# Attention on eight cores: value matmuls one step later, unit-end work spread over steps, and GpSimd takes loads, weight sums and the normalization

**Profiler page.** How to read it: one execution, slowest core, us unless ns; L and a number is a source line. 1 busy time by engine, 2 the same in 40 slices (tenths; PEclk the granted TensorE clock), 3 DMA queues, 4 the chain that set the end, 5 groups by cost and what they waited for, 6 DMA issues and landing times.

```text
span 5246.6 us, 66925 instructions; the slowest of 8 cores (5220.8 to 5246.6 us)
## 1 busy us (share of the span) xinstructions
PE 4376.3 (83%) x20340; PEld 1944.0 (37%) x20340; DVE 2737.8 (52%) x4447; ACT 2033.7 (39%) x2711; POOL 624.7 (12%) x608
## 2 busy tenths in 40 slices
PE   5876676767876887588885889998999989999897
PEld 2332333323332333233332334443444434444443
DVE  2455656757775785477787754226032252322341
ACT  5454636637755777366664441110011110111100
POOL 1234000000000000012221002111021110111100
PEclk8997888889997998799998999999999999999998
DMA  8675454353335333599996993222232213322132
GB/s 283 180 221 178 129 165 125 93 164 121 107 100 187 103 110 96 184 305 290 300 304 201 275 307 109 77 77 78 87 129 77 77 57 109 129 77 77 65 101 85
DMA packets 246316, 778.44 MB, mean 148 GB/s; under 512 B 27969, under 2 KB 79313, under 8 KB 236498
## 3 DMA queue, kind: packets, MB, share of 16 engines
q1 hardware_dynamic: 159346, 463.71, 28.1%
q10 hardware_dynamic: 59904, 218.13, 13.7%
q0 software_dynamic: 26720, 92.31, 4.8%
HBM read 673.37 MB, written 100.66 MB: 148 GB/s over the span
## 4 chain that ended last, share of the span: by engine, by line
PE 36%; DMA 10%; DVE 5%; issue 5%; ACT 1%; POOL 1%; DVEq 0%; SPq 0%; ACTq 0%; POOLq 0%
PE psG L945 13%; PE psU L953 13%; PE psD L989 10%; DMA wgu_tern<-wgu 3%; DMA h<-w_down 1%; DMA stg<-w_up 1%; DVE wgu L1115 1%; DMA h<-w_up 1%; DMA stg<-w_down 1%; ACT sgn L1009 1%; DVE wdq L1115 1%; POOL ssum L1059 1%; DVE h L1243 1%; DMA stg<-w_gate 1%; DMA h<-w_gate 1%
## 5 line engine op out<-in xcount | busy, mean ns | idle before, releaser
L945 PE MATMUL psG<-xqTb,wgu 128*128 128x512 bf16 x4096 | 948.4, 386 | 93.7 <-DVE gtr L1199 78.5
L989 PE MATMUL psD<-wdq,h 128*128 128x512 fp8e4 x4096 | 926.1, 386 | 74.6 <-DVE h L1243 43.8
L953 PE MATMUL psU<-xqTb,wgu 128*128 128x512 bf16 x4096 | 925.7, 379 | 7.2 <-DVE h L1207 7.2
L714 DVE TENSOR_REDUCE mtp<-psA 128x1 f32<-128x512 f32 (+3 forms) x1280 | 729.6, 607 | 246.3 <-PE psA L511 145.6
L637 ACT ACTIVATE pT<-psS 128x1024 bf16<-128x1024 f32 (+3 forms) x640 | 556.0, 893 | 263.4 <-PE psS L531 96.6
L945 PEld LDWEIGHTS psG<-xqTb,wgu 128*128 128x128 fp8e4 x4096 | 402.3, 99 | 607.5 <-issue 149.9
L989 PEld LDWEIGHTS psD<-wdq,h 128*128 128x128 bf16 x4096 | 402.6, 99 | 602.4 <-issue 149.6
L1026 ACT ACTIVATE gtr<-gtr 128x512 f32<-128x512 f32 x256 | 161.0, 629 | 1141.7 <-DVE gtr L1199 1141.5
L953 PEld LDWEIGHTS psU<-xqTb,wgu 128*128 128x128 fp8e4 x4096 | 397.8, 98 | 499.4 <-issue 25.6
L1059 POOL TENSOR_TENSOR ssum<-ssum,sqc 128x512 f32<-128x512 f32 x252 | 337.1, 1338 | 1435.9 <-ACT sqc L1017 1435.1
L148 ACT ACTIVATE pp_stg<-pp_stg 128x1024 f32<-128x1024 f32 x384 | 403.5, 1051 | 261.0 <-DMA pp_stg<-w_gate 140.0
(11 more groups left out here) (163 smaller groups left out, 3992.5 us busy)
## 6 DMA issues: line engine op xcount, KB each, us to landing
wgu<-wgu_tern SPq DMA_DIRECT2D x192, 512.0 KB, 3.3
pp_stg<-w_gate ACTq DMA_DIRECT2D x128, 512.0 KB, 4.9
pp_stg<-w_up ACTq DMA_DIRECT2D x128, 512.0 KB, 3.9
pp_stg<-w_down ACTq DMA_DIRECT2D x128, 512.0 KB, 3.9
wdq<-wd_tern SPq DMA_DIRECT2D x96, 512.0 KB, 3.3
h<-w_down SPq DMA_DIRECT2D x68, 512.0 KB, 11.0
wgu_tern<-wgu POOLq DMA_DIRECT2D x64, 512.0 KB, 8.2
stg<-w_gate SPq DMA_DIRECT2D x62, 512.0 KB, 8.0
```

Of the source, the lines that this page charges most:

```text
L714: vector.tensor_reduce(mtp[u % 2][:, col:col + 1], psA[a % 2][:, 0:w], AX.X, OP.max).then_inc(a_ev, 1)
L945: t = tensor.matmul(psG[i % 2][:], wgu[i % 3][:, kc * 128:(kc + 1) * 128], xqv[:, kc], start=(kc == 0), stop=(kc == 15))
L953: t = tensor.matmul(psU[i % 2][:], wgu[i % 3][:, D + kc * 128:D + (kc + 1) * 128], xqv[:, kc], start=(kc == 0), stop=(kc == 15))
L989: t = tensor.matmul(psD[m][:], h2q(ht)[:, m * 128:(m + 1) * 128], wdq[J % 2][:, hh * 512:(hh + 1) * 512], start=(ht == 0), stop=(ht == NFH ...
```

**Starting point.**

| what | value |
|---|---|
| time, median of 3 runs | 5342.98 us (5247.64 to 5374.93) |
| the profiled execution's own time | 5248.18 us |
| its span, slowest core (core 3) | 5246.6 us |
| spans of the eight cores | 5220.8 to 5246.6 us |
| granted TensorE clock, mean of the span | 0.923 |
| busy over the span: PE, DVE, ACT, POOL | 4376.3, 2737.8, 2033.7, 624.7 us |
| attention, 512 to 2106 us, busy: PE, DVE, ACT, POOL | 1191.8, 1079.8, 1005.2, 0.0 us |
| granted clock: 512 to 672, 672 to 900, 956 to 1240, 1240 to 1655, 1655 to 2106 us | 0.80, 0.82, 0.81, 0.92, 0.93 |

**Computes.**

```python
scores = jnp.einsum('bhqd,bhkd->bhqk', q, k_rep) / scale
scores = jnp.where((kpos > qpos)[None, None], -jnp.inf, scores)
attn = jax.nn.softmax(scores, axis=-1)
out = jnp.einsum('bhqk,bhkd->bhqd', attn, v_rep)
...
return out @ Wo + bo
...
def weight_quant(w):
    scale = 1.0 / jnp.clip(jnp.mean(jnp.abs(w)), 1e-05, None)
    return jnp.clip(jnp.round(w * scale), -1, 1) / scale
...
x = _layernorm(x + attention(x), axis=-1)
x = _layernorm(x + _L0_ffn_ref(x, w_gate, w_up, w_down), axis=-1)
```

**Patch.** TensorE's value matmuls of a step are emitted after the scores and maxima matmuls of the next step. The transposes of a unit's maxima move from the unit's last maxima slot to step 1 of the following unit, and VectorE's two operations before them are split and put at step 0. VectorE copies psO out at step 1 instead of step 0; ScalarE inverts the sums after step 2 instead of step 1, and takes no weight piece in steps 0 to 2. GpSimd now issues all loads of the staging buffers in the attention stage, normalizes each unit, and sums the absolute values of 96 pieces by itself: 0, 1, 2 and 3 times 16 pieces in blocks 0 to 3, through the halves of tqm, with xqt's memory for the intermediate. ScalarE has 184 pieces left in this stage, 13 instead of 24 beside each output projection. In the norm of a block VectorE empties the transposes of the rows before while ScalarE works on tqm.

```diff
+    NST = NPP + 32 - NPQ
 
     def stage_load(eng, i):
 
         if i >= 2:
             eng.wait_ge(pp_red, i - 1)
         src = pp_src(i) if i < NPA else wo_h.ap()[i - NPA] if i < NPA + 32 else pp_src(i - 32)
-        eng.dma_start(out=pp_stg[i % 2][:], in_=src).then_inc(d_pp[i % 2], 16)
+        eng.dma_start(out=pp_stg[i % 2][:], in_=src).then_inc(d_pp[i % 2] if i < NPA else d_ps[i % 2], 16)
+
+    def stage_wait(scalar, i):
+        if i < NPA:
+            scalar.wait_ge(d_pp[i % 2], 16 * (i // 2 + 1))
+        else:
+            scalar.wait_ge(d_ps[i % 2], 16 * ((i - NPA) // 2 + 1))
...
-    BESIDE_WO = 24
+    BESIDE_WO = [4, 3, 3, 3]
+
+    def pieces_by(g, u, kt):
+
+        s = step0(u) + (kt + 1 if kt > 2 else 0)
+        if g == 0:
+            return s // 2
+        return 32 + sum(BESIDE_WO) * g + (NST - NPA - 32 - 4 * sum(BESIDE_WO)) * (s - 64) // (STEPS - 64)
+
+    def pool_pieces(g):
+
+        return 16 * sum(POOL_PIECES[:g])
 
     def na(u):
 
@@ -415,8 +435,14 @@
 
     def chunks(u, kt):
 
-        n = na(u + 2) + 1 if u + 2 < NU else 0
-        return range(kt * n // nst(u), (kt + 1) * n // nst(u))
+        n = na(u + 2) if u + 2 < NU else 0
+        out = [(u + 2, j) for j in range(kt * n // nst(u), (kt + 1) * n // nst(u))]
+        if kt == 1 and 1 <= u < NU - 1:
+            out.insert(1, (u + 1, na(u + 1)))
+        return out
+
+
+    POOL_PIECES = [0, 1, 2, 3]
...
-                for j in chunks(u, kt):
-                    max_chunk(u + 2, j)
-                value_step(u, kt)
+                for v, j in chunks(u, kt):
+                    max_chunk(v, j)
+                if i > 0:
+                    value_step(*steps[i - 1])
                 if g > 0 and i == 1:
                     input_transposes(g - 1, 3)
+            value_step(*steps[-1])
...
             i = NPA + k
             if k < 32:
-                scalar.wait_ge(d_pp[i % 2], 16 * (i // 2 + 1))
+                stage_wait(scalar, i)
                 scalar.activation(wo[:, k * 1024:(k + 1) * 1024], pp_stg[i % 2][:], AF.Copy).then_inc(pp_red, 1)
             else:
                 pp_sum(scalar, i)
-            if i + 2 < NST:
-                stage_load(scalar, i + 2)
...
                     if kt == 1 and u > 16 * g:
                         log_sums(u - 1)
+                    if kt == 2 and u > 16 * g:
                         invert_sums(u - 1)
-                    n = 32 * (s + 1) // 60 if s < 60 else \
-                        32 + BESIDE_WO * g + (NST - NPA - 32 - 4 * BESIDE_WO) * (s + 1 - 60) // (STEPS - 60)
-                    while k < n:
+                    for k in range(k, pieces_by(g, u, kt)):
                         staged(k)
-                        k += 1
+                    k = pieces_by(g, u, kt)
             log_sums(16 * g + 15)
             invert_sums(16 * g + 15)
             for m in range(4):
                 gm = 4 * g + m
-                for _ in range(BESIDE_WO // 4):
+                for k in range(k, k + BESIDE_WO[m]):
                     staged(k)
-                    k += 1
+                k += 1
...
+        pown = Own(gpsimd, own_p)
+        pown.done(gpsimd.memset(qacc[:], 0.0))
+        tmp = xqt[:].bitcast(F32)
+
+        def piece_load(q):
+            if q >= 2:
+                gpsimd.wait_ge(pq_d, q - 1)
+            gpsimd.dma_start(out=tqm[:, (q % 2) * 1024:(q % 2 + 1) * 1024],
+                             in_=pp_src(NPP - NPQ + q)).then_inc(d_pq[q % 2], 16)
+
+        def piece_sum(q):
+
+            w = tqm[:, (q % 2) * 1024:(q % 2 + 1) * 1024]
+            gpsimd.wait_ge(d_pq[q % 2], 16 * (q // 2 + 1))
+            pown.done(gpsimd.tensor_scalar(tmp, w, 0.0, 2.0, OP.max, OP.mult))
+            pown.done(gpsimd.tensor_tensor(tmp, tmp, w, OP.subtract))
+            pown.done(gpsimd.tensor_tensor(qacc[:], qacc[:], tmp[:, 0:512], OP.add))
+            gpsimd.tensor_tensor(qacc[:], qacc[:], tmp[:, 512:1024], OP.add).then_inc(pq_d, 1)
+            gpsimd.wait_ge(pq_d, q + 1)
+
+        def normalize(u):
+            g, p = divmod(u, 16)
+            gpsimd.wait_ge(rc_d, u + 1)
+            gpsimd.wait_ge(u_ev, 2 * u + 2)
+            if p == 0 and g > 0:
+                gpsimd.wait_ge(wo_mm, 16 * g)
+            gpsimd.tensor_tensor(attn[:, p * 512:(p + 1) * 512], av[:], rec[:], OP.mult).then_inc(nrm_d, 1)
+
+        k = 2
+        for g in range(NQB):
+            q1 = pool_pieces(g + 1)
+            if g > 0:
+                gpsimd.wait_ge(xq_d, 4 * g)
+                for q in range(pool_pieces(g), pool_pieces(g) + 2):
+                    piece_load(q)
+            for u in range(16 * g, 16 * g + 16):
+                if u > 16 * g:
+                    normalize(u - 1)
+                if u == 16 * g + 1 and g > 0:
+                    gpsimd.wait_ge(a_mm, PSA["x", g - 1, 3, 1] + 1)
+                q0 = pool_pieces(g) + POOL_PIECES[g] * 16 * (u - 16 * g - 1) // 14 if 16 * g < u < 16 * g + 15 else 0
+                qn = pool_pieces(g) + POOL_PIECES[g] * 16 * (u - 16 * g) // 14 if 16 * g < u < 16 * g + 15 else 0
+                for q in range(q0, qn):
+                    piece_sum(q)
+                    if q + 2 < q1:
+                        piece_load(q + 2)
+                for k in range(k, min(pieces_by(g, u, nst(u) - 1) + 2, NST - NPA)):
+                    stage_load(gpsimd, NPA + k)
+                k = min(pieces_by(g, u, nst(u) - 1) + 2, NST - NPA)
+            normalize(16 * g + 15)
+            for k in range(k, min(k + sum(BESIDE_WO), NST - NPA)):
+                stage_load(gpsimd, NPA + k)
+            k = min(pieces_by(g, 16 * g + 15, nst(16 * g) - 1) + sum(BESIDE_WO) + 2, NST - NPA)
...
+        def row_maxima(u):
+            vector.wait_ge(a_ev, PSA["a", u, na(u) - 1] + 1)
+            vector.tensor_reduce(mrow[u % 2][:], mtp[u % 2][:].rearrange("p (m c) -> p m c", c=4)[:, :, 0:u // 16 + 1],
+                                 AX.X, OP.max).then_inc(mr_d, 1)
+
+        def minus_maxima(u):
+            vector.wait_ge(mr_d, u + 1)
+            if u >= 1:
+                vector.wait_ge(a_mm, PSA["a", u - 1, na(u - 1)] + 1)
+            mv = mt[:].rearrange("p (t h c) -> p t h c", t=4, h=2)
+            vector.tensor_scalar(mv[:, :, 0:2, 0], mrow[u % 2][:].rearrange("p (t h) -> p t h", h=2),
+                                 -1.0, None, OP.mult).then_inc(mt_d, 1)
...
-        def normalize(u):
-            g, p = divmod(u, 16)
-            vector.wait_ge(rc_d, u + 1)
-            vector.wait_ge(u_ev, 2 * u + 2)
-            if p == 0 and g > 0:
-                vector.wait_ge(wo_mm, 16 * g)
-            vector.tensor_tensor(attn[:, p * 512:(p + 1) * 512], av[:], rec[:], OP.mult).then_inc(nrm_d, 1)
...
                 for kt in range(nst(u)):
-                    if kt == 0 and u > 16 * g:
+                    if kt == 0 and 1 <= u < NU - 1:
+                        row_maxima(u + 1)
+                    if kt == 1 and u > 16 * g:
                         take_values(u - 1)
-                    for j in chunks(u, kt):
-                        max_chunk(u + 2, j)
-                    if kt == 1 and u > 16 * g:
-                        normalize(u - 1)
+                    for i, (v, j) in enumerate(chunks(u, kt)):
+                        max_chunk(v, j)
+                        if kt == 0 and i == 0 and 1 <= u < NU - 1:
+                            minus_maxima(u + 1)
+                    if kt == 0 and u == NU - 2:
+                        minus_maxima(u + 1)
                     if kt == 1 and u == 16 * g and g > 0:
                         spread_input(g - 1, 3)
                 if u < 3:
                     spread_keys(u + 1)
             take_values(16 * g + 15)
-            normalize(16 * g + 15)
             for m in range(4):
                 norm_quant(g, m)
-                if m > 0:
-                    spread_input(g, m - 1)
         spread_input(NQB - 1, 3)
+        vector.wait_ge(pq_d, NPQ)
+        vector.tensor_reduce(ppart[:, NPP - NPQ:NPP - NPQ + 1], qacc[:], AX.X, OP.add)
```

More of the change, by code:

```diff
@@ L20 @@
 NEG = -1.0e30
-NPP, NPA = 384, 104
+NPP, NPA, NPQ = 384, 104, 96
 SWAP = [i ^ 1 for i in range(32)]
@@ L118, in build @@
     pp_stg = [sb(ab, f"pp_stg{i}", [128, 1024], F32) for i in range(2)]
-    d_pp = sem2("d_pp")
+    d_pp, d_ps = sem2("d_pp"), sem2("d_ps")
     pp_red = sem("pp_red")
@@ L132, in pp_src @@
         return wd_h.ap()[(j - 128) // 2, :, c0:c0 + 1024]
-    NST = NPP + 32
+    NST = NPP + 32 - NPQ
     def stage_load(eng, i):
@@ L383, in build @@
     ln1 = sb(bst, "ln1", [128, 24], F32)
+    qacc = sb(bst, "qacc", [128, 512], F32)
     psS = [ps(bst, f"psS{i}", [128, 1024], F32) for i in range(2)]
@@ L391, in build @@
     b_ini, bo_p, kp_d = sem("b_ini"), sem("bo_p"), sem("kp_d")
-    a_mm, a_ev, mt_d = sem("a_mm"), sem("a_ev"), sem("mt_d")
+    a_mm, a_ev, mr_d, mt_d = sem("a_mm"), sem("a_ev"), sem("mr_d"), sem("mt_d")
+    d_pq, pq_d, own_p = sem2("d_pq"), sem("pq_d"), sem("own_p")
```

(21 more changed lines are left out.)

**Outcome.** The kernel now needs 8.3% more time.

The kernel after took 5718.76 us (median of 4 runs, 5672.47 to 5759.24), the kernel before 5348.86 us (5247.64 to 5374.93). The ratio is 1.083, interval 1.0678 to 1.0982: the change made the kernel slower by 8.3%. Each kernel runs in a faster and a slower state, and this ratio and all others here compare only executions in the faster one, so that it is not the quotient of the two medians.

A forecast was written before the change was run, and what follows sets the result against it. Attention's 64 head-pair units were taken as bound by hand-offs between TensorE, VectorE and ScalarE. 5248 - 115 (stalls 95, projections 20) + 265 (block 3 170, block 2 95) = about 5400 us, range 5230 to 5560.

The forecast's parts named there:

- The main cause: Attention, blocks 2 and 3: GpSimd issues ScalarE's staging loads only behind its own sums, so ScalarE waits, exponentials behind it; +265 us.
- the length of a sum: GpSimd's sum of one piece: clamp about 1.1, subtract 2.2, two adds 2.6, with handshakes and load issue 6.6 us.
- The prediction's own sum for a unit of block 3: Three steps 4.5, normalization 1.3, sums 23, landing 4 to 5, piece 1.3, five steps 7: about 41 us against 29.
- a unit of block 2: With 2.3 sums and 2.75 pieces, about 31 against an estimated 22 us where a third piece falls.
- the two terms of +170 and +95 us: Time added by longer attention units: +170 us over block 3's 14 units, +95 us in block 2.
- 3 us a unit, 95 us: Attention, blocks 0 and 1: hand-off stalls taken out, with clock recovered after them, gain 3 us a unit, -95 us.
- 20 us were set down: Output projections after the attention blocks: shorter, -20 us in all.
- The way to the other side: Loads come in time, stalls vanish in all 64 units, time near 5050 us; chance of over 2% faster 0.17.

**Why the prediction had the direction right and the size wrong.**

It said slower, near 5400 us, at most 5560; measured were 5718.76 us, ratio 1.083 (1.0678 to 1.0982).

**The main cause was named rightly.** ScalarE sums staged weight pieces between its exponentials, and two are loaded ahead. In blocks 2 and 3 it comes to its third piece of a unit, whose load GpSimd issues only behind all of that unit's own sums; exponentials wait behind the piece, and TensorE behind the exponentials. After the change ScalarE stood 540.0 us for w_up pieces and 132.6 us for w_down pieces (41.4 and 61.5 before), and blocks 2 and 3 took 555.9 and 820.1 us instead of 364.3 and 451.2. With only the staging loads given back to ScalarE, and all sums left on GpSimd, the kernel took 5204.3 us, 1.2% less than before. With GpSimd still the issuer, but one load behind each sum, it took 5332.5 us. So it is the place of the loads in GpSimd's order that made the kernel slower.

**The step that failed is the length of a sum.** The prediction put a sum of one weight piece on GpSimd at 6.6 us and its first operation, clamp and doubling of 1024 columns, at about 1.1 us, from a conversion of 2048 columns that took 1.88. It took 3.63 us, and a sum 10.2 us (2100.98 to 2111.17 us in the trace after). A form was priced by another form: that is 2.5 of the 3.6 us that were missing. The other 1.1 us are mostly the waits between the four operations and the issue of the next load, put at 0.7 us and measured at 1.7. The prediction's own sum for a unit of block 3 holds with the measured length: 4.5 + 1.3 + 3.43 x 10.2 + 5 + 1.3 + 7 = 54.1 us, and the 14 units measured 54.6 us on average ((2536.21 - 1771.29) / 14) against 28.3 before. By the same sum a unit of block 2 has 4.5 + 1.3 + 2.29 x 10.2 + 5 + 1.3 + 3.5 = 39 us where a third piece falls (the prediction had 31). Ten of the first fourteen units have one, and measured 41.7 us on average; the other four measured about 20 us; together that is 35.5 against 22.2 before. So the two terms of +170 and +95 us should have been about +350 and +180 us; blocks 3 and 2 lost 368.9 and 191.6. With a plain copy of 1.04 us in place of the clamp, which is what the prediction had priced, a sum took 7.56 us, the ratio fell from 1.083 to 1.038 (the profiled execution took 5457.2 us), and blocks 2 and 3 together lost 364 us and not 560.

The page "GPSIMD Engine Reference" of the Trainium skill, section "Elementwise — side-by-side cycle accounting", puts tensor_tensor at about 2.6 cycles an element; by its clock of 1.2 GHz an estimate for 1024 columns is 2.2 us. The trace agrees (2.34 us). For the form with scalar operands that section has no figure, but it says that '"use DVE for elementwise" stays the rule'. The trace of the kernel after agrees: VectorE (DVE) took 1.35 us for a multiplication and an addition with two scalar operands over 2048 columns of float32, GpSimd 3.63 us for a maximum and a multiplication over 1024:

```profile
L839 DVE TENSOR_SCALAR z<-z,ln 128x2048 f32<-128x2048 f32 x16 | 21.6, 1352 | 1.7
```

**Blocks 0 and 1 gained less than said.** 3 us a unit, 95 us, were set down for the stalls taken out; measured were 31.6 us in block 0 and 9.9 in block 1. The stalls did go: TensorE's wait for the value bank fell from 58.7 to 1.9 us, that before the transposes of the maxima from 104.5 to 20.9. Part of what was missing in block 1 is the place of the loads again: one of its units took 27.2 us where its neighbours took 13.6 and 14.8, with 12.4 us of it ScalarE's wait for a piece, and with the staging loads given back to ScalarE the block took 243.3 us instead of 268.4. Part is another wait: in the kernel with the sums taken off GpSimd the four blocks together were only 70.7 us shorter than before, and TensorE waited 149.4 us for VectorE's reductions of the maxima where it had waited 60.2. So the waits at the unit's end seem to have partly stood in for this one; no run isolates that.

**The projections gained more than said.** 20 us were set down, 93.7 measured. Before, ScalarE ran six weight pieces ahead of each square root of the norm, each waiting for its own load, and VectorE stood 108.9 us for these roots. With three or four pieces it was 18.9 us in a kernel that kept the old order of the norm and had no sums on GpSimd; with the new order of the norm that kernel was as fast (ratios 0.9658 and 0.9655), and with the loads on ScalarE the four projections took 350.7 us against 348.0. So neither that order nor the issuer of the loads shortened them, and the number of pieces is what is left, with the wait to support it; no run put the 24 pieces back alone. The row for that wait stood in the trace before and was not read. The two misses, 54 us too much for the blocks and 74 us too little for the projections, nearly cancel, which is luck: attention with its projections was forecast to lose 150 us and lost 425, and blocks 2 and 3 alone account for 295 us of difference, nearly all of it the length of a sum.

**The way to the other side was real, but needed another kernel.** "The loads come in time, near 5050 us" was the stated alternative. With no sums on GpSimd the rest of the change took 5084.8 us, ratio 0.9655 (0.9625 to 0.9685).

What stays open: whether the wait for VectorE's reductions grew because VectorE's operations were put at steps 0 and 1, or only because TensorE now reaches it sooner; the runs do not tell these apart. Nor was it tried why the form with scalar operands is slow on GpSimd.

**What to carry to other kernels.**

Here a load issued from an engine that also computes waited behind what stood ahead of it in that engine's program (ScalarE's third piece 28.88 us, in the unit shown). When work is moved onto an idle engine, write down its whole sequence for one period, see where each issue falls, and compare with the moment at which the consumer wants it; busy share says nothing of it, since GpSimd was busy for only 486 of block 3's 820 us. Price an operation by a row of the same form, type and operand count, add the waits between dependent operations from a row too, and if there is none, carry the range of the forms that there are (here 1.0 to 3.6 us for 1024 columns) into the range of the time.

**What the runs showed of the hardware that was not expected.**

On GpSimd 128 x 1024 float32 took 1.04 us as a copy, 2.34 us as a subtraction of two tensors, 2.77 us with one scalar operation (max) and 3.63 us with two (max, then multiply), so one input with a scalar was slower than two inputs. The waits between dependent operations of a sum took 0.13 to 0.15 us each on GpSimd, and 0.62 us passed between its last add and the issue of the load that waits for it. GpSimd's add and multiply of 512 columns took 1.26 to 1.27 us in block 1 after the change, where VectorE was busy for 190 of 268 us and read mostly from PSUM.
